# A first chunk in full f32, its residual and bias summed by TensorE, and a new order of steps, in a gated recurrence with a routed attention behind it

## The chip, the cores and the metric

The kernel runs on all 8 cores of one Trainium2 chip. Each core takes two of the sixteen sequences and all of the weights, and no core talks to another. The time is the device time of the slowest core in microseconds, as the median of several executions. Engines are named as in the profile: PE is TensorE (PEld its weight loads), DVE is VectorE, ACT is ScalarE, POOL is GpSimd, SP is SyncE, which issues the transfers.

## The reference

For every sequence of 1024 tokens and 256 channels, with all of it in f32:

```
u = x @ Wi.T + bi
g = sigmoid(x @ Wg.T + bg)
h[t] = g[t] * h[t-1] + (1 - g[t]) * u[t]                # over time
x1 = layernorm(x + h @ Wo.T + bo)                       # no scale, no shift, eps 1e-5

xn = x1 / max(|x1|, 1e-12)   (per token)
sn = sim / max(|sim|, 1e-12) (per expert, 8 experts)
logits = xn @ sn - sigmoid(gates)
mask = logits > 0, or the two highest where none is
q, k, v = sum over experts e of mask[t, e] * (x1 @ proj[e])      # 256 -> 128 each
o = softmax(causal(q k' / sqrt(128))) v
w = softmax over the masked experts of relu(logits)
y = layernorm(x1 + sum over e of mask * w[t, e] * (o @ o_proj[e]))
```

## The kernel before

The 2048 tokens of a core are cut in five **chunks**: chunks 0 and 1 are the two halves (256 tokens) of the first 512, chunks 2, 3 and 4 have 512 tokens each. A chunk passes through these steps, whose names stand in the table of steps.

- `x_split`: ACT rounds the transposed input to a high part `xh`, and DVE (chunks 0, 3, 4) or POOL (chunks 1 and 2, lines 1243 to 1248) subtracts it to get the low part `xl`. `w_prep` does the same with the three mixer weights (the low part of the output weight is POOL's, line 1239).
- `gate`, `inp`: PE projects in three passes of rounded f32 (high by high, low by high, high by low, line 539). `tanh` on ACT, `scan_in` and `scan` on DVE give `hbuf`, and `h_split` splits it in `xh` and `xl` again.
- `x1_sum`: PE multiplies `h` by the output weight, again in three passes. `x_bias` (POOL, line 1254) has meanwhile added the bias to the residual in `x1`. `x1_add` (DVE, lines 979 and 982) adds the sum to it and takes the statistics. `ln` aggregates them on DVE (line 993), then POOL adds eps (line 1261) and raises to the power -0.5 (line 1263). `ln_apply` (DVE, line 1000) normalizes.
- `norm_root`: POOL multiplies the variance by 256 and takes its root (lines 1268 and 1270), DVE makes the reciprocal of the norm from it. `x1_turn` transposes `x1` on PE (line 599), ACT and DVE split the result in `x1t`. `logits` on PE, then `route_mask` on DVE, a chain of 13 small instructions from line 1042 to line 1066, then `mask_turn`: a transpose on PE (line 620) and a copy to `maskt` by DVE (line 1074).
- The mask must reach all partitions. For chunk 0 that is done on PE and ACT (`spread`, lines 630 and 790). For the others `maskt` is stored to DRAM (`mask_rows`, line 515) and loaded back as `mk` (`mask_load`, line 524).
- `mask c e` (DVE, line 1116) multiplies `x1t` by the mask of expert e, and `qkv c e o` adds expert e's share to the projection o (0, 1, 2 for q, k, v) in six matmuls of f16 pairs. The weights of these are split in halves by experts: `w_high` (ACT) and `w_low` (DVE, line 926).
- Then attention by tiles of 128 tokens (`score`, `exp`, `p_turn`, `pv`), `weigh`, `o_proj b j part` (four parts of two experts: parts 0 and 2 are added into `x1` by DVE, line 1181, parts 1 and 3 are scaled by ACT and added by POOL, line 1281), `tile_end` (DVE: adds the two, statistics), and `fin b j n`: POOL adds eps (line 1287) and takes the root (line 1289), DVE normalizes n tiles (line 1200), SP stores.

**What sets the order.** Each engine runs its own program, in the order of one table, `STEPS`, written out by hand: `walk` goes through it and issues on each engine the part that the step has there. Engines meet only at semaphores, so the place of a step in the table fixes what is queued behind what on each engine. Which PSUM bank a step uses, and whom it waits for there, follows from the same table. Transfers are issued by SP in one queue: mixer weights, transposed input of chunks 0 and 1, small inputs, `bias_o`, the input `x` of the first 512 tokens, transposed input of chunk 2, then the large weights. `keep_warm` is four matmuls of 512 columns whose result nobody reads.

## Time and profile before

| | us |
|---|---|
| median of 3 runs | 277.32 (277.24 to 279.08) |
| the profiled execution, its own time | 276.9 |
| its span on the slowest core (core 6) | 275.2 |
| spans of the eight cores | 272.0 to 275.2 |
| PE busy | 257.9 (94%) |
| DVE busy | 214.6 (78%) |
| ACT busy | 104.9 (38%) |
| POOL busy | 79.3 (29%) |

The time of the execution is its longest span and what lies around it, here 1.7 us. A busy PE is not a PE at its peak: matmuls overlap in the records and the clock can be at either of two levels, so PE's share is read together with the granted clock. By the chain of waits, 80% of the span goes through PE.

### The profile page before, as it was taken

How to read it: one execution, taken by the hardware profiler on the slowest of the kernel's cores; microseconds unless marked ns; L12 is line 12 of the kernel's file. 1: busy time of each engine (PE TensorE's matmuls, PEld its weight loads, DVE VectorE, ACT ScalarE, POOL GpSimd, SP SyncE). 2: the span in 40 equal slices, each digit the busy share in tenths (PEclk: the TensorE clock that was granted, in tenths of full speed). 3: DMA queues.
4: the chain of work that ended last, by engine and by line, in shares of the span. 5: the costliest groups of instructions: out<-in, count | busy, mean ns of one | idle time of the engine just before them, and what ended most of it. 6: DMA issues, size and time to landing. Idle time of an engine off the chain costs nothing.

```text
span 275.2 us, 4589 instructions; the slowest of 8 cores (272.0 to 275.2 us)
## 1 busy us (share of the span) xinstructions
PE 257.9 (94%) x1607; PEld 157.4 (57%) x1607; DVE 214.6 (78%) x487; ACT 104.9 (38%) x222; POOL 79.3 (29%) x110
## 2 busy tenths in 40 slices
PE   8768899899999999999999999999999999999980
PEld 2655679778987465555557464444554444556640
DVE  2688987979889979969779866589866858676785
ACT  1755463322151143514543342133434224445640
POOL 4286061007100030073001321233305453310574
PEclk9995979999999999999999999999999999999998
DMA  5889930232017000230000000411000011002001
GB/s 112 197 233 274 289 102 2 43 77 37 2 26 207 0 0 2 61 93 2 2 0 0 2 0 4 114 40 64 14 2 0 0 34 45 0 1 79 1 21 57
DMA packets 12886, 15.41 MB, mean 56 GB/s; under 512 B 1472, under 2 KB 9024, under 8 KB 12864
## 3 DMA queue, kind: packets, MB, share of 16 engines
q1 hardware_dynamic: 12864, 15.12, 20.8%
q8 instruction: 13, 0.21, 0.3%
q14 instruction: 9, 0.07, 0.1%
HBM read 12.99 MB, written 2.13 MB: 55 GB/s over the span
## 4 chain that ended last, share of the span: by engine, by line
PE 80%; DVE 8%; DMA 5%; POOL 2%; issue 2%; ACT 1%; SPq 0%; POOLq 0%; DVEq 0%; ACTq 0%
PE banks L539 73%; PE banks L675 3%; DMA p<-w_mixer 2%; DVE x L1181 2%; DMA mask_rows<-maskt 1%; PE banks L599 1%; DMA mk<-mask_rows 1%; POOL x L1254 1%; DVE hbuf L960 1%; DVE xm L1116 1%; PE banks L654 1%; POOL sim_n L1232 1%; PE banks L563 1%; DVE wqkv L926 1%; DVE st L1191 0%
## 5 line engine op out<-in xcount | busy, mean ns | idle before, releaser
L539 PE MATMUL banks<-xm,wqkv 128*128 128x512 f16 (+1 forms) x720 | 134.6, 338 | 0.5 <-DVE xm L1116 0.4
L539 PEld LDWEIGHTS banks<-xm,wqkv 128*128 128x128 f16 x720 | 69.5, 98 | 51.8 <-issue 1.9
L1281 POOL TENSOR_TENSOR side<-side,tmp 128x256 f32<-128x256 f32 x48 | 38.5, 802 | 117.0 <-ACT tmp L869 114.2
L539 PE MATMUL banks<-wo_e,a 128*128 128x512 f16 x192 | 46.5, 379 | 0.1
L1116 DVE TENSOR_TENSOR xm<-x1t,mk 128x2048 f16<-128x2048 f16 (+1 forms) x40 | 40.0, 1032 | 0.5 <-DMA mk<-mask_rows 0.5
L1181 DVE SCALAR_TENSOR_TENSOR x<-banks,cw,x 128x256 f32<-128x256 f32 x64 | 30.8, 482 | 5.2 <-PE banks L539 2.0
L539 PEld LDWEIGHTS banks<-wo_e,a 128*128 128x128 f16 x192 | 18.4, 98 | 20.9 <-issue 0.7
L539 PE MATMUL banks<-xh,wr 128*128 128x512 f32 (+1 forms) x80 | 24.1, 391 | 6.0 <-POOL xl L1247 3.4
L869 ACT ACTIVATE tmp<-banks,cw 128x256 f32<-128x256 f32 x48 | 20.6, 472 | 16.2 <-issue 8.0
L837 ACT ACTIVATE pt<-banks 128x512 f16<-128x512 f32 (+3 forms) x24 | 11.8, 490 | 35.7 <-PE banks L675 26.3
L1146 DVE TENSOR_TENSOR pt<-banks,pt 128x512 f16<-128x512 f32 (+3 forms) x24 | 13.3, 552 | 13.4 <-ACT pt L837 13.4
L1261 POOL TENSOR_TENSOR vp<-mv,epsilons 128x4 f32<-128x4 f32 (+1 forms) x5 | 2.1, 419 | 61.9 <-DVE mv L993 61.9
L539 PEld LDWEIGHTS banks<-xh,wr 128*128 128x128 f32 x80 | 14.3, 203 | 9.3 <-issue 6.1
L869 ACT ACTIVATE side<-banks,cw 128x256 f32<-128x256 f32 x16 | 7.6, 474 | 28.2 <-issue 13.3
L824 ACT ACTIVATE p<-banks,negmax 128x128 f32<-128x128 f32 (+7 forms) x16 | 11.8, 741 | 10.5 <-DVE negmax L1136 10.4
L539 PE MATMUL banks<-xl,wr 128*128 128x512 f32 (+1 forms) x40 | 14.9, 371 | 0.0
L1136 DVE TENSOR_REDUCE negmax<-banks 128x1 f32<-128x128 f32 (+7 forms) x16 | 12.0, 752 | 3.4 <-PE banks L668 3.1
L539 PE MATMUL banks<-qk 128*128 128x512 f16 (+3 forms) x72 | 13.9, 326 | 0.0
L539 PE MATMUL banks<-pt,v 128*128 128x128 f16 (+3 forms) x126 | 12.8, 257 | 0.0
L539 PE MATMUL banks<-wr,xh 128*128 128x256 f32 x64 | 12.1, 289 | 0.5 <-DVE maskt L1074 0.4
L675 PE MATMUL banks<-ident,p 128*128 128x128 f32 x72 | 11.9, 274 | 0.0
L539 PEld LDWEIGHTS banks<-pt,v 128*128 128x128 f16 x126 | 9.0, 98 | 4.6 <-issue 0.9
(140 smaller groups left out, 325.4 us busy)
## 6 DMA issues: line engine op xcount, KB each, us to landing
mk<-mask_rows SPq DMA_DIRECT2D x12, 256.0 KB, 4.8
x<-x SPq DMA_DIRECT2D x4, 512.0 KB, 9.3
y<-x SPq DMA_DIRECT2D x3, 512.0 KB, 2.9
pt<-o_proj SPq DMA_DIRECT2D x1, 1024.0 KB, 8.5
hbuf<-xt SPq DMA_DIRECT2D x4, 256.0 KB, 5.2
p<-w_mixer SPq DMA_DIRECT2D x3, 256.0 KB, 6.2
xm<-xt SPq DMA_DIRECT2D x4, 128.0 KB, 5.0
xm<-xt SPq DMA_DIRECT2D x2, 256.0 KB, 9.8
```

Source lines behind the costliest of these rows:

```text
L539: r = pe.matmul(dst, lhsT=w, rhs=m, start=first and n == 0, stop=last and n == len(pairs) - 1)
L563: r = pe.matmul(bank_of("keep_warm", n), lhsT=identb[:, :], rhs=identb[:, :].unsqueeze(1).to_broadcast([P, UT, P]), start=True, stop=True)
L599: r = pe.transpose(bank_of("x1_turn", c, k)[:, n * P:(n + 1) * P], x1[:, g, k * P:(k + 1) * P], ident[:, :])
L675: r = pe.transpose(bank_of("p_turn", b, j, part)[:, n * P:(n + 1) * P], p32[:, j % 2, kt * P:(kt + 1) * P], ident[:, :])
L824: act.activation(p32[:, j % 2, 0:w], bank_of("score", b, j)[:, 0:w], ACT.Exp, bias=negmax[:, g:g + 1], accum_out=psums[:, g:g + 1]).then_i ...
L837: act.activation(pt[:, 0, UT * part:UT * part + n, (j % UT) * P:(j % UT + 1) * P], bank_of("p_turn", b, j, part)[:, 0:n * P].rearrange("p ...
L869: act.activation(dst, bank_of("o_proj", b, j, part)[:, i * C:(i + 1) * C], ACT.Copy, scale=cw[:, j, 2 * part + i:2 * part + i + 1]).then_i ...
L1116: dve.tensor_tensor(xm[:, e, :, tok], x1t[:, u % X1T_RING, :, tok], mk[:, e // 2, e % 2, tok].unsqueeze(1).to_broadcast([P, 2 * KC, tok.st ...
L1136: dve.reduce_max(negmax[:, g:g + 1], bank_of("score", b, j)[:, 0:w], AX.X, negate=True).then_inc(sem("max_found"), 1)
L1146: dve.tensor_tensor(dst[:, 1], bank_of("p_turn", b, j, part)[:, 0:n * P].rearrange("p (n q) -> p n q", n=n), dst[:, 0], ALU.subtract).then ...
L1181: dve.scalar_tensor_tensor(x1[:, NT * b + j, :], bank_of("o_proj", b, j, part)[:, i * C:(i + 1) * C], cw[:, j, 2 * part + i:2 * part + i + ...
L1281: pool.tensor_tensor(side[:, j % 2, :], side[:, j % 2, :], tmp[:, n % TMP_RING, :], ALU.add).then_inc(sem("side_added"), 1)
```

## The change

Four things change.

1. **Chunk 0 in full f32.** `gate`, `inp` and `x1_sum` of chunk 0 take the raw weights and inputs in full f32, one matmul where three were. Its `x_split` and `h_split` are gone. In `x1_sum` PE also adds the bias (a matmul of one row of ones by the bias) and the residual (the transposed input by the identity), so `x_bias 0` and the addition of `x1_add 0` are gone: DVE takes the statistics from PSUM, and `ln_apply 0` reads PSUM. SP loads only the second half of the first 512 tokens of `x`.
2. **One POOL instruction per norm.** DVE adds eps to the variance, and POOL only takes the power, in `ln`. In `norm_root` the factor 256 moves as 16 into a DVE instruction that was there already. In `fin` DVE adds eps for the last four tiles alone.
3. **What waits changes with it**: `x_load` and the counts of the split signals are one chunk lower, and the scans of chunk 2 wait for `x1_sum 0`.
4. **All steps stand in a new order.**

What the order does on the engines is shown at three places, each as the rows before and the rows of the change. The waits of an instruction stand in brackets.

**POOL, from the split of chunk 1 to the first normalization.** `xl` is the low part of the transposed input, `x` the residual, `vp` the variance with eps, `rs` its inverse root, `nroot` the root. Before:

```order
L1247 TENSOR_TENSOR xl<-xm,xh 128x256 [waits xh_ready] x2
L1239 TENSOR_TENSOR wr<-p,wr 128x512 [waits w_high]
L1232 TENSOR_TENSOR sim_n<-sim_n,roots 128x8 [waits free7]
L1254 TENSOR_TENSOR x<-x,bias_o 128x512 [waits bias_o_loaded,x_loaded0] x2
L1247 TENSOR_TENSOR xl<-xm,xh 128x512 [waits xh_ready] x2
L1261 TENSOR_TENSOR vp<-mv,epsilons 128x2 [waits ln_stats]
L1263 TENSOR_TENSOR rs<-vp,roots 128x2 [waits ln_var]
L1268 TENSOR_TENSOR vp<-mv,channels 128x2
L1270 TENSOR_TENSOR nroot<-vp,roots 128x2 [waits ln_var]
```

The change:

```order
L1304 TENSOR_TENSOR xl<-xm,xh 128x256 [waits xh_ready] x2
L1289 TENSOR_TENSOR sim_n<-sim_n,roots 128x8 [waits free7]
L1296 TENSOR_TENSOR wr<-p,wr 128x512 [waits w_high]
L1304 TENSOR_TENSOR xl<-xm,xh 128x512 [waits xh_ready] x2
L1320 TENSOR_TENSOR rs<-vp,roots 128x2 [waits ln_var]
L1313 TENSOR_TENSOR x<-x,bias_o 128x512 [waits bias_o_loaded,x_loaded0]
L1325 TENSOR_TENSOR nroot<-mv,roots 128x2
```

Both additions of the bias have left the way of chunk 2's split and of the first root: one is gone, the other stands behind the root, which is one instruction instead of two.

**DVE, from the first mask to the second half of the input of chunk 2.** `maskb` is the end of `route_mask 0`, `maskt` its transpose, `wqkv` with 1024 columns a `w_low`, `xm` with 4x256 one `mask 0 e`. Before:

```order
L1066 SCALAR_TENSOR_TENSOR maskb<-rt 128x2x8 [waits mask_step]
L926 SCALAR_TENSOR_TENSOR wqkv<-xm,wqkv 128x1024 [waits qkv_high]
L1074 CAST maskt<-banks 32x128 [waits full5]
L979 TENSOR_TENSOR x<-banks,x 128x512 [waits xb_ready,full4]
L982 BN_STATS st<-x 128x6 [waits free4]
L982 BN_STATS st<-x 128x6
L1116 TENSOR_TENSOR xm<-x1t,mk 128x4x256 [waits mask_spread] x4
L993 BN_AGGR mv<-st 128x2 [waits ln_partial,consts]
L993 BN_AGGR mv<-st 128x2
L1116 TENSOR_TENSOR xm<-x1t,mk 128x4x256 [waits w_lows,mask_spread]
L926 SCALAR_TENSOR_TENSOR wqkv<-pt,wqkv 128x1024 [waits qkv_high]
```

The change:

```order
L1028 TENSOR_TENSOR x<-banks,x 128x512 [waits xb_ready,full4]
L1031 BN_STATS st<-x 128x6 [waits free4]
L1031 BN_STATS st<-x 128x6
L1129 CAST maskt<-banks 32x128 [waits full5]
L964 SCALAR_TENSOR_TENSOR wqkv<-xm,wqkv 128x1024 [waits qkv_high] x2
L1171 TENSOR_TENSOR xm<-x1t,mk 128x4x256 [waits mask_spread] x4
L1171 TENSOR_TENSOR xm<-x1t,mk 128x4x256 [waits w_lows,mask_spread]
L1042 BN_AGGR mv<-st 128x2 [waits ln_partial,consts]
L1042 BN_AGGR mv<-st 128x2
L1045 TENSOR_SCALAR vp<-mv 128x2 [waits ln_stats]
L1135 TENSOR_SCALAR rt<-rt 128x16 [waits mask_ready]
```

`x1_add 1` now comes before the copy of the transposed mask, and two `w_low` behind it (before, one stood in front of the copy and one earlier still); then the five instructions of `route_max 0` (the first is the last row; before, they came behind all qkv steps of chunk 0). On PE, `gate 2 1` has gone from before `logits 0` to behind `spread`, `x1_sum 1 0` from behind `logits 0` to before it, and the eight matmuls of `keep_warm` stand together behind `logits 0`, where before four of them preceded `x1_turn 0`.

**DVE, in the last four tiles.** `cw` is the end of `weigh 3`, `a` a low part of the attention output of one tile, `x<-x,mv,rs` a normalization of a finished tile, `x<-banks,cw,x` an addition of two experts. Before:

```order
L1169 SCALAR_TENSOR_TENSOR cw<-gw,pinv 128x32 [waits side_scaled,sum_inverted]
L1156 SCALAR_TENSOR_TENSOR a<-banks,a 128x128 [waits ah_ready]
L1181 SCALAR_TENSOR_TENSOR x<-banks,cw,x 128x256 [waits main_added,full4,weighed]
L1181 SCALAR_TENSOR_TENSOR x<-banks,cw,x 128x256 [waits main_added]
L1146 TENSOR_TENSOR pt<-banks,pt 128x4x128 [waits pth_ready]
```

The change:

```order
L1224 SCALAR_TENSOR_TENSOR cw<-gw,pinv 128x32 [waits side_scaled,sum_inverted]
L1258 TENSOR_SCALAR x<-x,mv,rs 128x256 [waits fin_rstd]
L1258 TENSOR_SCALAR x<-x,mv,rs 128x256 x3
L1211 SCALAR_TENSOR_TENSOR a<-banks,a 128x128 [waits ah_ready]
L1236 SCALAR_TENSOR_TENSOR x<-banks,cw,x 128x256 [waits main_added,full4,weighed]
```

The four normalizations of `fin 1 0 4`, which stood several steps earlier, now stand between `weigh 3` and the work of tile 5.

The diff, with two or three lines of the table of steps and the rest cut to its core:

```diff
+ROOT_C = 16.0
+RAW = 0
...
-    h_split 1 1 | route_mask 0 | x1_sum 1 0 | keep_warm 1 | w_high 1 0 | w_low 1 0 | mask_turn 0 | spread 0 | spread 1 |
...
-qkv 4 7 2 | p_turn 1 6 0 | v_turn 3 | score 1 7 | p_turn 1 6 1 | pv_tile 4 | exp 1 7 | weigh 3 | pv_tile 5 |
...
+    x1_turn 0 0 | sim_norm 3 | x1_turn 0 1 | tanh 2 0 | x1_sum 1 0 | sim_norm 4 | logits 0 | keep_warm 0 | keep_warm 1 |
...
+qkv 4 7 2 | p_turn 1 6 0 | v_turn 3 | score 1 7 | p_turn 1 6 1 | pv_tile 4 | exp 1 7 | weigh 3 | fin 1 0 4 | pv_tile 5 |
...
         bank = (early if c < 3 else later)[name][n]
+        if (name, c) == ("x1_sum", RAW):
+            signal, reads = "x1_ready", 2
         if c in (0, 2) and name in ("gate", "inp"):
...
+        def last_tiles(b, j):
+            return b == B - 1 and j >= UT
...
             def load_x(u):
                 b, h, tok, t4 = unit(u)
-                sp.dma_start(x1[:, tiles(u), :], x[b, tok, :].rearrange("(j p) c -> p j c", p=P)).then_inc(sem(f"x_loaded{u}"), 16)
+                own = tiles(u)
+                if u == CHUNKS[RAW][0]:
+                    tok, own = slice(CHUNKS[RAW][2], tok.stop), slice(SPREAD_T, own.stop)
+                sp.dma_start(x1[:, own, :], x[b, tok, :].rearrange("(j p) c -> p j c", p=P)).then_inc(sem(f"x_loaded{u}"), 16)
...
             def project(name, which, c, m):
-                if c == 0:
+                bank_ready(pe, (name, c, m))
+                if c == RAW:
+                    pe.wait_ge(sem(f"w_loaded{which}"), 16)
+                    pe.wait_ge(sem(f"xt_loaded{c}"), 32)
+                    for k in range(KC):
+                        r = pe.matmul(bank_of(name, c, m)[:, 0:tok.stop - tok.start], lhsT=w_raw[:, which, k, m * P:(m + 1) * P],
+                                      rhs=x_raw(u)[:, k, tok], start=k == 0, stop=k == KC - 1)
+                    r.then_inc(full_signal(name, c, m), 1)
+                    return
+                if c == RAW + 1:
                     pe.wait_ge(sem("w_split"), 1 if name == "gate" else 2)
-                bank_ready(pe, (name, c, m))
                 for k in range(KC):
...
             def x1_sum(c, g):
                 u, at, _ = chunk(c)
-                wait(pe, "hl_ready", KC * (c + 1))
-                if c == 0:
-                    pe.wait_ge(sem("out_w_split"), 1)
+                if c == RAW:
+                    wait(pe, "scanned", KC * (c + 1))
+                    pe.wait_ge(sem(f"w_loaded{OUT_W}"), 16)
+                else:
+                    wait(pe, "hl_ready", KC * c)
+                    if c == RAW + 1:
+                        pe.wait_ge(sem("out_w_split"), 1)
                 bank_ready(pe, ("x1_sum", c, g))
...
                     tok = slice(at.start + (2 * g + t) * P, at.start + (2 * g + t + 1) * P)
-                    pairs = [(xs, w) for k in range(KC) for w, xs in split(
-                        lambda s: wr[:, s, OUT_W, k, :], lambda s: (xh, xl)[s][:, u % 2, k, tok])]
-                    r = passes(bank_of("x1_sum", c, g)[:, t * C:(t + 1) * C], pairs)
+                    if c == RAW:
+                        pe.wait_ge(sem("bias_o_loaded"), 16)
+                        dst = bank_of("x1_sum", c, g)[:, t * C:(t + 1) * C]
+                        pe.matmul(dst, lhsT=ones[0:1, :], rhs=bias_o[0:1, :], start=True, stop=False)
+                        for k in range(KC):
+                            pe.matmul(dst[:, k * P:(k + 1) * P], lhsT=x_raw(u)[:, k, tok], rhs=ident[:, :], start=False, stop=False)
+                        for k in range(KC):
+                            r = pe.matmul(dst, lhsT=hbuf[:, k, tok], rhs=w_raw[:, OUT_W, k, :], start=False, stop=k == KC - 1)
+                    else:
+                        pairs = [(xs, w) for k in range(KC) for w, xs in split(
+                            lambda s: wr[:, s, OUT_W, k, :], lambda s: (xh, xl)[s][:, u % 2, k, tok])]
+                        r = passes(bank_of("x1_sum", c, g)[:, t * C:(t + 1) * C], pairs)
                 r.then_inc(full_signal("x1_sum", c, g), 1)
...
-                    wait(dve, "hh_ready", KC * FIRST_CHUNK[u])
+                    wait(dve, "hh_ready", KC * (FIRST_CHUNK[u] - 1))
+                    if u == 1:
+                        bank_full(dve, "x1_sum", RAW, 0)
...
             def h_split(c, m):
-                wait(dve, "hh_ready", KC * c + m + 1)
+                if c == RAW:
+                    wait(dve, "scanned", KC * c + m + 1)
+                else:
+                    wait(dve, "hh_ready", KC * (c - 1) + m + 1)
                 if c in CARRIED:
...
                     dve.tensor_copy(hlast[:, m:m + 1], hbuf[:, m, tok.stop - 1:tok.stop]).then_inc(sem("carried"), 1)
+                if c == RAW:
+                    return
                 dve.tensor_tensor(xl[:, u % 2, m, tok], hbuf[:, m, tok], xh[:, u % 2, m, tok].bitcast(f32),
...
             def x1_add(c, g):
...
                 bank_full(dve, "x1_sum", c, g)
-                wait(dve, "xb_ready", c + 1)
+                if c == RAW:
+                    for i in range(2):
+                        dve.bn_stats(st[:, t.start + i, :], bank_of("x1_sum", c, g)[:, i * C:(i + 1) * C]).then_inc(sem("ln_partial"), 1)
+                    return
+                wait(dve, "xb_ready", c)
                 first = t.start + 2 * g
...
                 r.then_inc(sem("ln_stats"), 1)
+                wait(dve, "ln_stats", c + 1)
+                dve.tensor_scalar(vp[:, c % 2, 0:t.stop - t.start], mv[:, t, 1], EPS, None, ALU.add).then_inc(sem("ln_var"), 1)
...
             def ln_apply(c):
...
                 for g in range(t.start, t.stop):
-                    dve.tensor_scalar(x1[:, g, :], x1[:, g, :], mv[:, g, 0:1], rs[:, g:g + 1],
-                                      ALU.subtract, ALU.mult).then_inc(sem("x1_ready"), 1)
+                    if c == RAW:
+                        dve.tensor_scalar(x1[:, g, :], bank_of("x1_sum", c, 0)[:, g * C:(g + 1) * C], mv[:, g, 0:1], rs[:, g:g + 1],
+                                          ALU.subtract, ALU.mult).then_inc(sem("x1_ready"), 1)
+                    else:
+                        dve.tensor_scalar(x1[:, g, :], x1[:, g, :], mv[:, g, 0:1], rs[:, g:g + 1],
+                                          ALU.subtract, ALU.mult).then_inc(sem("x1_ready"), 1)
...
                 wait(dve, "norm_step", 3 * c + 1)
-                dve.tensor_scalar(rnorm[:, 1, 0:n], rnorm[:, 0, 0:n], NORM_FLOOR, UP, ALU.max, ALU.mult).then_inc(sem("norm_step"), 1)
+                dve.tensor_scalar(rnorm[:, 1, 0:n], rnorm[:, 0, 0:n], NORM_FLOOR / ROOT_C, ROOT_C * UP, ALU.max, ALU.mult).then_inc(sem("norm_step"), 1)
                 wait(dve, "norm_step", 3 * c + 2)
...
                 dve.bn_aggr(mv[:, g, :], st[:, g, :]).then_inc(sem("fin_stats"), 1)
+                if last_tiles(b, j):
+                    wait(dve, "fin_stats", g + 1)
+                    dve.tensor_scalar(vp2[:, g:g + 1], mv[:, g, 1:2], EPS, None, ALU.add).then_inc(sem("fin_var"), 1)
...
             def ln(c):
...
-                wait(pool, "ln_stats", c + 1)
-                pool.tensor_tensor(vp[:, 0, 0:n], mv[:, t, 1], epsilons[:, 0:n], ALU.add).then_inc(sem("ln_var"), 1)
-                wait(pool, "ln_var", 2 * c + 1)
-                pool.tensor_tensor(rs[:, t], vp[:, 0, 0:n], roots[:, E:E + n], ALU.pow).then_inc(sem("ln_rstd"), 1)
+                wait(pool, "ln_var", c + 1)
+                pool.tensor_tensor(rs[:, t], vp[:, c % 2, 0:n], roots[:, E:E + n], ALU.pow).then_inc(sem("ln_rstd"), 1)
...
             def norm_root(c):
...
-                pool.tensor_tensor(vp[:, 1, 0:n], mv[:, t, 1], channels[:, 0:n], ALU.mult).then_inc(sem("ln_var"), 1)
-                wait(pool, "ln_var", 2 * c + 2)
-                pool.tensor_tensor(nroot[:, t], vp[:, 1, 0:n], roots[:, 0:n], ALU.pow).then_inc(sem("norm_rooted"), 1)
+                pool.tensor_tensor(nroot[:, t], mv[:, t, 1], roots[:, 0:n], ALU.pow).then_inc(sem("norm_rooted"), 1)
...
             def fin(b, j, n):
...
                 at = slice(NT * b + j, NT * b + j + n)
-                pool.tensor_tensor(vp2[:, at], mv[:, at, 1], epsilons[:, 0:n], ALU.add).then_inc(sem("fin_var"), n)
+                if not last_tiles(b, j):
+                    pool.tensor_tensor(vp2[:, at], mv[:, at, 1], epsilons[:, 0:n], ALU.add).then_inc(sem("fin_var"), n)
                 wait(pool, "fin_var", NT * b + j + n)
```

## Rows read from the trace of the kernel before

**Rows 1.** The page: busy tenths and granted clock in 40 slices of 6.9 us.

```profile
PE   8768899899999999999999999999999999999980
...
PEclk9995979999999999999999999999999999999998
```

**Rows 2.** Stretches: us; busy of PE, PEld, DVE, ACT, POOL; clock, DMA share, GB/s.

```profile
18.00:21.50 3.50, 0.12 (x2) 0.00 (x0) 3.47 (x8) 1.25 (x3) 3.50 (x4) 0.83 0.84 235
21.50:27.00 5.50, 5.45 (x15) 3.46 (x16) 4.81 (x16) 3.43 (x5) 3.70 (x5) 0.50 0.95 275
30.00:33.60 3.60, 2.45 (x25) 1.51 (x23) 3.46 (x13) 0.50 (x2) 0.00 (x0) 1.00 0.99 279
33.60:37.20 3.60, 3.60 (x14) 2.39 (x12) 3.60 (x10) 3.60 (x7) 0.55 (x1) 0.55 0.82 259
32.40:54.00 21.60, 20.90 (x176) 17.58 (x176) 18.61 (x42) 10.62 (x16) 5.36 (x5) 0.92 0.24 71
62.60:254.00 191.40, 191.02 (x1155) 109.56 (x1156) 151.80 (x332) 68.21 (x152) 46.68 (x56) 1.00 0.11 29
```

**Rows 3.** Timeline, start: start us, us, instruction, count, idle before it.

```profile
17.52 2.62 POOL L1254 TENSOR_TENSOR x<-x,bias_o 128x512 f32<-128x512 f32 x2
...
18.55 1.15 ACT L751 ACTIVATE xh<-xm 128x512 fp32r<-128x512 f32 x2 [1.84 <-DMA xm<-xt]
...
20.08 2.57 POOL L1247 TENSOR_TENSOR xl<-xm,xh 128x512 fp32r<-128x512 f32 x2
...
21.55 1.19 PE L539 MATMUL banks<-xh,wr 128*128 128x512 f32 x2 [3.44 <-POOL xl L1247]
...
22.60 0.58 POOL L1261 TENSOR_TENSOR vp<-mv,epsilons 128x2 f32<-128x2 f32 x1
...
23.27 1.09 POOL L1263 TENSOR_TENSOR rs<-vp,roots 128x2 f32<-128x2 f32 x1
...
24.26 1.93 PE L563 MATMUL banks<-identb 128*128 128x512 bf16 x4
```

**Rows 4.** Chain of waits: start us, us, instruction, count.

```profile
10.15 1.69 PE banks L539 x12
...
158.60 0.87 PE banks L599 x8
```

**Rows 5.** Timeline, first router and first masks.

```profile
29.04 0.17 DVE L1042 TENSOR_TENSOR rt<-banks,rnorm 128x16 f32<-128x16 f32 x1 [0.33 <-PE banks L539]
...
32.41 0.20 DVE L1074 CAST maskt<-banks 32x128 f16<-32x128 bf16 x1
...
36.14 1.08 PE L539 MATMUL banks<-xm,wqkv 128*128 128x256 f16 x4
```

**Rows 6.** Groups of DVE from 32.4 to 54 us: count, busy us, mean ns.

```profile
L926 DVE SCALAR_TENSOR_TENSOR wqkv<-xm,wqkv 128x1024 f16<-128x1024 f32 x3 | 3.6, 1213 | 0.0
...
L979 DVE TENSOR_TENSOR x<-banks,x 128x512 f32<-128x512 f32 x1 | 0.7, 669 | 0.0
...
L982 DVE BATCH_NORM_STATS2 st<-x 128x6 f32<-128x256 f32 x2 | 0.8, 418 | 0.0
...
L1045 DVE TENSOR_TENSOR rt<-rt,gate_sb 128x16 f32<-128x16 f32 x1 | 0.2, 174 | 0.0
```

**Rows 7.** Chain of waits, from the second mask to its use.

```profile
54.53 3.89 DMA mask_rows<-maskt
...
61.90 0.70 DVE xm L1116
```

**Rows 8.** Timeline, last four tiles.

```profile
255.59 1.00 DVE L1181 SCALAR_TENSOR_TENSOR x<-banks,cw,x 128x256 f32<-128x256 f32 x2 [0.94 <-issue]
...
262.26 0.56 POOL L1289 TENSOR_TENSOR rs<-vp,roots 128x1 f32<-128x1 f32 x1
...
271.43 0.18 DVE L1194 BATCH_NORM_AGGREGATE mv<-st 128x2 f32<-128x6 f32 x1
...
272.62 0.41 DVE L1200 TENSOR_SCALAR x<-x,mv,rs 128x256 f32<-128x256 f32 x1 [0.71 <-POOL rs L1289]
```

263 lines of the change are left out of this document (135 added, 128 removed).

## The prediction, made before the changed kernel ran

> **What bounds the kernel now.** I read the busy tenths first, then stretches, then the timeline where PE is not full. The page has PE at 9 tenths or more nearly everywhere from the tenth slice on, and less in the first nine and the last two; the clock row has its low digits, 5 and 7, in the same early slices [rows 1]. From 62.6 to 254 us PE is busy for 191.0 of 191.4 us at full clock [rows 2]: nothing that another engine does there can shorten the time, and only less or more matmul work, or a new wait, can move it. So the change is worth what it does ahead of 62.6 us and behind 254 us.
>
> Ahead of it PE waits twice, and each wait costs a second time. In 18.0 to 21.5 us PE is busy for 0.12 of 3.5 us, and the clock is at its lower level (0.50, 1.2 instead of 2.4 GHz) for the 5.5 us after it; a shorter starvation, 2.45 of 3.6 us busy from 30 us on, is followed by a clock of 0.55 for 3.6 us [rows 2]. The first wait is POOL's: two additions of the bias (2.62 us) stand ahead of the two splits of chunk 2 (2.57 us), whose input had been there for ACT since 18.55; PE resumes at 21.55, runs `gate 2 0` and four idle matmuls at half clock to 24.26 + 1.93 = 26.19, and only then turns `x1` [rows 3]. From there a chain leads to the first mask (`maskt` at 32.41) and to the first qkv matmuls at 36.14 [rows 5]. In 32.4 to 54 us DVE has 18.6 us of work in 21.6 [rows 2]; its end is the second mask, and the trip of that mask through DRAM (store issued 54.53, first product 61.90 and 0.70 long) is what qkv of chunk 1 starts after, at 62.6 [rows 7].
>
> **The start.** POOL's two bias additions are no longer in front. The input of chunk 2 lands up to 256 KB / 235 GB/s = 1.1 us sooner, as half of the load ahead of it is gone [rows 2]; ACT's first half needs 0.58 (half of 1.15), so POOL can start between 18.0 and 19.1 [rows 3]. I take 18.6, and the two splits end at 21.2. Then only the power stands before the normalization (1.09; the 0.58 of the addition on POOL is gone [rows 3], a DVE instruction of some 0.17, the size of the small one in [rows 6], takes its place earlier). Root at 22.3, first normalized tile at 22.8, and PE turns `x1` at 22.8 where it did at 26.19: **-3.4 us**.
>
> Does full f32 eat this? 12 passes of 256 columns took 1.69 us, 0.14 each; a full f32 matmul of 256 columns costs no less. From above: the transposes, f32 data of 128 columns, take 0.87 / 8 = 0.11 each [rows 4], and if each of the two halves of an f32 matmul runs at their pace, 256 columns cost 2 x 2 x 0.11 = 0.44. Projections: 8 x 0.44 = 3.5 against 24 x 0.14 = 3.4, nothing. `x1_sum 0`: 8 equivalents of 256 columns (two tiles of bias, two half-width identities, two products), 3.5 against 12 x 0.14 = 1.7, so +1.8 at most and a gain of 0.6 at least price. Before, PE was through by 18.1 [rows 2]; it would be through at 17.5 to 19.9, less some 0.5 because chunk 0 waits for no split. I take the dear end, as the transposes are the only f32 operands of that size in the trace. Statistics (2 x 0.42 [rows 6]) and small ones end near 20.8, and POOL is busy until 21.2: hidden, with 0.4 us to spare. If POOL were free sooner, this would become the path.
>
> The Trainium skill (FP8 and Floating Point Precision, TensorE Precision Notes) says that true FP32 goes through the array in four passes. By it `x1_sum 0` alone has 8 x 4 passes against 12, which speaks against the change; four passes at full clock come out at the dear end above, and no row here shows such a matmul of size. By the cheap end or by this one the sum is the same, as long as POOL's splits end later.
>
> **To the first mask.** Between turning `x1` and the router PE did the transposes, `gate 2 1` and the logits in 29.04 - 26.19 = 2.85 us. Now `x1_sum 1 0` (12 x 0.14 = 1.7) is there in place of `gate 2 1`, at full clock; I keep 2.75. Router at 25.6; it had 32.41 - 29.04 = 3.37 us to the copy of `maskt` [rows 5], 2.35 of them its own chain of small instructions: to 27.95. Behind it `x1_add 1` (0.67 + 2 x 0.42 = 1.5, less overlap 1.4 [rows 6]) precedes the copy of `maskt`, where a part of one `w_low`, the other 1.03, did: `maskt` at 29.4, **-3.0 us**. POOL's bias addition for chunk 1 has moved behind the root and is half of 2.62 us long [rows 3]; the root of the norm behind it is due at the router, 2 us later. The eight idle matmuls (1.8 us) and `inp 2 0` fill PE while DVE routes.
>
> **To the second mask.** DVE had 18.6 us of work in this stretch. Out goes `x1_add 1`, 1.4; in come two `w_low` (2 x 1.21), the five of `route_max 0` (5 x 0.17) and an addition of eps (0.17) [rows 6]: 18.6 - 1.4 + 2.4 + 0.9 + 0.2 = 20.7, so DVE gets no pause any more. From 29.4 that gives 50.1 instead of 54.0 (half a microsecond ahead of the store [rows 7]); PE waits for DVE some four times on the way (second `v` weights, masks 5 and 6, the mask's transpose), 0.4 to 0.6 us each, and I add 0.6 where DVE waits back. The second mask is ready at 50.7: **-3.3**. Its trip of 7.4 us, `h_split 2` and the load of chunk 3's input keep their distances, and PE has 8.4 us of work (`x1_sum 2`, four qkv, `gate 3 0`, `inp 3 0`) to cover it. So qkv of chunk 1 starts at 59.4, **-3.2 us**. If the clock does not fall a second time, PE keeps up; that is part of this figure.
>
> **The long stretch.** The same matmuls at the same clock, 191 us: 0. PE is full, and DVE, at 151.8 of 191.4 us [rows 2], has a fifth to spare in the mean.
>
> **The last tiles.** DVE is what ends the kernel. `fin 1 0 4` now puts four normalizations (4 x 0.41, with overlap 1.35 to 1.64 [rows 8]) between `weigh 3` and tile 5. DVE had been idle for 0.94 there [rows 8] and for some 0.4 behind it, so 0 to 0.3 is left. `fin 1 4` stands behind two instead of four additions (0.5 each), and its root is ready at 262.26 + 0.56 = 262.82 however early DVE comes [rows 8]: a wait of some 0.6. DVE adds eps for four tiles, 4 x 0.15 (0.17 in [rows 6], less overlap). Out goes POOL's addition in the last chain, which took 271.61 to 272.62 with the power and the ways between [rows 8]; I take a third, -0.35. Sum **+0.9**, between 0 and +1.5.
>
> **The sum.** -3.2 + 0.9 = -2.3 us. Against the profiled execution: 276.9 - 2.3 = 274.6 us; the median of the runs is 0.4 above it, so 277.3 - 2.3 = **275.0 us**.
>
> **The rivals.**
>
> *A, the sum as it stands*, 275.0 (274.2 to 276.2 with its own bounds): 0.45.
>
> *B, the front gives more, or the end costs nothing.* At 18.0 us instead of 18.6 POOL is through 0.6 sooner; the end at 0 instead of +0.9. -3.2 - 0.6 = -3.8: 273.5. For it: every one of DVE's pauses in the end may swallow more. Against: the root of tile 4 hangs on POOL, which did not change. 0.2.
>
> *C, the chain runs into a new wait, or the clock falls once more.* If PE's pauses while DVE routes (27 to 32 us) end in the lower clock as they did, 3.6 us of PE at half, 1.8 us of work is lost: -0.5, 276.8. The same comes out if the f32 `x1_sum` is late by 1.8 us. 0.23.
>
> *D, slower.* PE is fed by a DVE without pause from 37 to 51 us, and stops some four times for half a microsecond. Before, PE busy for 2.45 of 3.6 us from 30 to 33.6 was followed by a clock of 0.55 [rows 2]. If the clock falls twice here, PE loses half of 5.5 and of 3.6 us, 4.6 us, or twice the half of 5.5, 5.5 us: -3.2 + 0.9 + 4.6 to 5.5 = +2.3 to +3.2, 279.6 to 280.5. It decides from the second such stretch of 0.5 in the clock row on; one alone is C. Against it: behind the early slices the clock row of before stays at 9 [rows 1], through three pauses of PE of 0.4 to 0.6 between 50 and 60 us. 0.12. The Trainium skill (TensorE: Matmul & The Clock Gate, HAM oscillation — how this bites in real kernels) describes kernels whose array drops to the lower clock between bursts again and again, and counts half of the time spent there as lost; by that rule the new order, with more and shorter pauses, would be this rival.
>
> **Range and chances.** A and B reach down to 273.2, C up to 277.3, D to 280.5. 273.0 to 278.6 leaves out D and a little of B. This kernel's measurements tell 1% (2.8 us) from no change. Faster by over 1% is below 274.5: B and a third of A, 0.36. Slower by over 1% is above 280.1: half of D, and some for a wait in the long stretch that I don't see, 0.08. Within 1%: 0.56.
>
> **What would show it.** PE turns `x1` near 22.8; the clock of the stretch before it is 1.0, not 0.5. `maskt` is written at 29.4, the second mask ends near 50.7, DVE has no pause between. qkv of chunk 1 starts at 59.4. From there to the last f16 products of `v` nothing changes in length. In the end the four normalizations stand where the 0.94 of idle time was, and the last one starts 0.9 us later, counted from `weigh 3`, than before. It is wrong if `x1_sum 0` ends behind 20.4, if the clock row has a second 5 between 30 and 52 us, or if PE waits anywhere from 60 to 250 us.

## The result and the profile after

The changed kernel takes **279.94 us** (median of 20 runs, 278.47 to 304.18) where the kernel before takes 277.02 on the same chips. The ratio is 1.0106, 95% interval 1.0081 to 1.0131: 1.1% slower, where 275.0 was forecast. (Executions in which a whole die ran at a lower clock reach up to 304 us; the ratios leave them out.) The profiled execution took 279.75 us; its slowest core has a span of 278.0 us, all eight 274.5 to 278.0 (before 272.0 to 275.2).

In the page of after the clock row has one low digit in its early slices, a 7 in the fourth, where [rows 1] had a 5 there and a 7 in the sixth. The busy row of TensorE (PE) has 7s in the seventh and thirteenth slice, where [rows 1] had 9s:

```profile
PE   7897997999997999999999999999999999999970
...
PEclk9997999999999999999999999999999999999996
```

The stretches that answer to [rows 2] (us; busy of PE, PEld, DVE, ACT, POOL; clock, DMA share, GB/s):

```profile
18.00:21.50 3.50, 3.20 (x15) 1.94 (x13) 3.22 (x6) 0.97 (x4) 3.50 (x3) 1.00 1.04 292
21.50:27.00 5.50, 4.28 (x26) 3.56 (x27) 3.46 (x18) 2.63 (x6) 2.87 (x3) 0.78 1.01 287
...
32.40:54.00 21.60, 18.38 (x155) 14.75 (x154) 20.90 (x47) 10.20 (x16) 4.71 (x3) 1.00 0.11 36
62.60:254.00 191.40, 189.32 (x1133) 107.88 (x1132) 151.22 (x324) 66.35 (x146) 44.02 (x50) 1.00 0.10 26
```

The starvation of 18.0 to 21.5 us is gone (3.20 busy instead of 0.12). The clock still falls on this core: it is at its lower level for 3.4 us from 24.5 us on (0.78 in the second row). On the other seven cores it stays at 1.00 through the start. But from 32.4 to 54 us PE is busy for 2.5 us less than before, and the long stretch, full before, has 2.1 us of idle time. The timeline shows where (start us, us, instruction, count, idle before it):

```profile
18.42 3.07 POOL L1304 TENSOR_TENSOR xl<-xm,xh 128x512 fp32r<-128x512 f32 x2
...
18.98 1.38 DVE L1015 TENSOR_TENSOR xl<-hbuf,xh 128x256 fp32r<-128x256 f32 x1
20.54 0.76 DVE L1023 BATCH_NORM_STATS2 st<-banks 128x6 f32<-128x256 f32 x2 [0.18 <-PE banks L620]
...
21.93 0.94 POOL L1320 TENSOR_TENSOR rs<-vp,roots 128x2 f32<-128x2 f32 x1 [0.44 <-DVE vp L1045]
...
23.61 0.91 PE L633 MATMUL banks<-ident,x 128*128 128x128 f32 x4 [1.10 <-DVE x L1052]
...
27.50 0.17 DVE L1097 TENSOR_TENSOR rt<-banks,rnorm 128x16 f32<-128x16 f32 x1 [1.29 <-PE banks L552]
...
31.16 0.21 DVE L1129 CAST maskt<-banks 32x128 f16<-32x128 bf16 x1
...
39.45 2.35 POOL L1313 TENSOR_TENSOR x<-x,bias_o 128x1024 f32<-128x1024 f32 x1
40.16 2.72 DVE L964 SCALAR_TENSOR_TENSOR wqkv<-xm,wqkv 128x1024 f16<-128x1024 f32 x1
...
43.46 1.21 DVE L964 SCALAR_TENSOR_TENSOR wqkv<-xm,wqkv 128x1024 f16<-128x1024 f32 x1
...
85.94 3.50 DVE L1171 TENSOR_TENSOR xm<-x1t,mk 128x2048 f16<-128x2048 f16 x3 [2.81 <-DMA mk<-mask_rows]
...
87.22 1.04 PE L552 MATMUL banks<-xm,wqkv 128*128 128x512 f16 x4 [1.52 <-DVE xm L1171]
```

Two things are to be seen. The same VectorE (DVE) instruction takes 1.21 us at 43.46 and 2.72 at 40.16, where GpSimd's (POOL's) addition of the bias lies beside it: it ends at 42.88, 1.08 us after that addition. And at 85.94 DVE waits 2.81 us for the third mask's load, and PE 1.52 us behind it.

Four marks cut every execution into five pieces. The table has their medians over the eight cores of one execution, in us, from the timelines. The ratio goes by the slowest core of many executions, so the two need not agree in full. The marks are: copies of the first, second and third mask (`maskt`), the weights of the last four tiles (`cw`), DVE's end.

| kernel | first mask | to the second | to the third | to cw | to the end | ratio to before, 95% |
|---|---|---|---|---|---|---|
| before | 32.4 | 21.2 | 22.9 | 175.9 | 18.8 | 1 |
| **changed** | 30.7 | 22.5 | 23.3 | 177.3 | 20.2 | 1.0106 (1.0081-1.0131) |
| code, order of before | 30.5 | 22.4 | 23.0 | 176.5 | 19.4 | 1.0023 (0.9982-1.0064) |
| last part back | 30.6 | 22.5 | 23.3 | 176.7 | 19.4 | 1.0101 (1.0036-1.0167) |
| logits first | 33.4 | 22.5 | 23.3 | 176.5 | 20.2 | 1.0162 (1.0089-1.0235) |
| bias held, new order | 30.5 | 21.0 | 24.8 | 176.5 | 20.2 | 1.0073 (1.0028-1.0117) |
| the same, held longer, last part back | 30.3 | 21.0 | 26.4 | 177.2 | 19.4 | 1.0113 (1.0079-1.0147) |
| code, order of before, bias held to 52 us | 31.0 | 20.4 | 25.0 | 176.5 | 19.4 | 1.0058 (1.0030-1.0086) |
| norm alone | 32.3 | 22.4 | 22.9 | 175.9 | 18.8 | 1.0079 (1.0048-1.0111) |
| raw start alone | 30.5 | 20.3 | 22.9 | 176.0 | 19.4 | 0.9964 (0.9936-0.9992) |
| the same, epsilon back | 31.0 | 20.3 | 22.9 | 176.2 | 18.8 | 0.9961 (0.9921-1.0000) |
| the same, x load late | 32.3 | 21.9 | 22.9 | 175.9 | 18.8 | 0.9941 (0.9908-0.9974) |
| code, order of before, short hold | 31.8 | 20.5 | 23.0 | 176.5 | 19.4 | 0.9945 (0.9909-0.9981) |
| new order, two instructions | 31.3 | 22.6 | 23.1 | 176.6 | 20.2 | 1.0023 (0.9991-1.0054) |
| **short hold, epsilon back** | 31.5 | 20.5 | 23.0 | 176.5 | 18.8 | 0.9926 (0.9891-0.9960) |
| new order, two instructions, last part back | 30.7 | 22.6 | 23.2 | 177.0 | 18.8 | 0.9977 (0.9936-1.0018) |

For the changed kernel the pieces give -1.7 + 1.3 + 0.4 + 1.4 + 1.4 = +2.8 us, close to the measured loss of 2.9. The last stretch has the same length on all eight cores within 0.03 us; the first mask varies by 1 to 6 us between them (in the short hold one core is 8.4 us behind the median). In the kernel before, the 21.2 us to the second mask lie between two groups: four cores have 20.3, and the four whose clock was at its lower level for 3.4 us from 33 or 34 us on have 21.9.

### The profile page after: what moved, and what is told of

Its sections match the earlier page's. It is cut to its first block, busy times and chain, and to the rows that moved or that the text cites. A ratio compares the mean times of both kernels' runs of the same rounds, so it can differ in the third digit from the quotient of the medians.

```text
span 278.0 us, 4575 instructions; the slowest of 8 cores (274.5 to 278.0 us)
## 1 busy us (share of the span) xinstructions
PE 258.5 (93%) x1607; PEld 156.9 (56%) x1607; DVE 219.0 (79%) x491; ACT 103.3 (37%) x218; POOL 73.7 (27%) x94
## 4 chain that ended last, share of the span: by engine, by line
PE 72%; DVE 14%; DMA 5%; POOL 3%; issue 2%; ACT 2%; SPq 1%; POOLq 0%; DVEq 0%; ACTq 0%
PE banks L552 67%; PE banks L709 3%; DVE wqkv L964 2%; DMA mk<-mask_rows 2%; DMA bias_ig<-b_mixer 2%; DVE xm L1171 2%; DVE x L1236 1%; DVE hbuf L1000 1%; PE banks L633 1%; POOL xl L1304 1%; DMA mask_rows<-maskt 1%; POOL side L1336 1%; PE banks L688 1%; DVE x L1244 1%; DVE st L1246 0%
## 5 line engine op out<-in xcount | busy, mean ns | idle before, releaser
L1336 POOL TENSOR_TENSOR side<-side,tmp 128x256 f32<-128x256 f32 x48 | 37.6, 783 | 114.3 <-ACT tmp L907 111.6
L1171 DVE TENSOR_TENSOR xm<-x1t,mk 128x2048 f16<-128x2048 f16 (+1 forms) x40 | 41.2, 1065 | 3.4 <-DMA mk<-mask_rows 3.4
L907 ACT ACTIVATE tmp<-banks,cw 128x256 f32<-128x256 f32 x48 | 20.5, 470 | 17.4 <-issue 12.5
L1320 POOL TENSOR_TENSOR rs<-vp,roots 128x4 f32<-128x4 f32 (+1 forms) x5 | 4.7, 938 | 67.4 <-DVE vp L1045 67.4
L552 PE MATMUL banks<-xh,wr 128*128 128x512 f32 (+1 forms) x64 | 19.6, 390 | 1.3 <-POOL xl L1304 0.9
L907 ACT ACTIVATE side<-banks,cw 128x256 f32<-128x256 f32 x16 | 7.6, 473 | 31.3 <-PE banks L552 16.5
L552 PEld LDWEIGHTS banks<-xh,wr 128*128 128x128 f32 x64 | 10.9, 188 | 4.3 <-POOL xl L1304 1.4
L552 PE MATMUL banks<-xl,wr 128*128 128x512 f32 (+1 forms) x32 | 11.7, 365 | 0.0
```

Of the source, the lines that this page charges most:

```text
L552: r = pe.matmul(dst, lhsT=w, rhs=m, start=first and n == 0, stop=last and n == len(pairs) - 1)
L907: act.activation(dst, bank_of("o_proj", b, j, part)[:, i * C:(i + 1) * C], ACT.Copy, scale=cw[:, j, 2 * part + i:2 * part + i + 1]).then_i ...
L1171: dve.tensor_tensor(xm[:, e, :, tok], x1t[:, u % X1T_RING, :, tok], mk[:, e // 2, e % 2, tok].unsqueeze(1).to_broadcast([P, 2 * KC, tok.st ...
L1320: pool.tensor_tensor(rs[:, t], vp[:, c % 2, 0:n], roots[:, E:E + n], ALU.pow).then_inc(sem("ln_rstd"), 1)
L1336: pool.tensor_tensor(side[:, j % 2, :], side[:, j % 2, :], tmp[:, n % TMP_RING, :], ALU.add).then_inc(sem("side_added"), 1)
```

## The experiments

**All the code, the order of before.** Only the table `STEPS` is exchanged.

> All of the change's code (first projections and first residual sum in raw f32, bias added by TensorE, one GpSimd instruction per norm, epsilon on VectorE in the last tiles), with the order list of the kernel before. Theory ORDER (the loss of 2.9 us is made by the new order: about +1.4 in the last tiles, +1.5 at the masks of chunk 2, and a front gain of which only 0.8 is left): the code alone costs nothing, and the run comes out at 275.5 to 277.5, with no wait for the masks of chunk 2 and a last stretch (weights of the last four tiles to the end) of 18.6 + 0.6 = 19.2 us at most, against 20.0 in the changed kernel. Rival CODE (raw f32 at a clock that falls, and more VectorE instructions): 279 to 280.5, since then the order is not what cost.

The ratio is 1.0023. Its interval holds 1 and lies below that of the changed kernel, so the order is part of the loss, and CODE falls; the 278.4 us are above what ORDER gave as well. The gain at the first mask (1.9 us) is gone by the second: 22.4 us between them. The timeline of core 0 has the reason, again beside POOL's addition:

```profile
37.73 2.34 POOL L1293 TENSOR_TENSOR x<-x,bias_o 128x1024 f32<-128x1024 f32 x1
37.78 2.77 DVE L1035 TENSOR_SCALAR x<-x,mv,rs 128x256 f32<-128x256 f32 x2
...
41.26 0.66 PE L613 MATMUL banks<-ident,x 128*128 128x128 f32 x4 [1.87 <-DVE tmp L961]
```

**The last part put back** (from `qkv 4 4 2` on).

> The changed kernel with the part of the order list from the fifth step of the last chunk's v projections (qkv 4 4 2) to the end put back as it was before. Theory ORDER: in the trace VectorE goes from the weights (cw) to its end in 20.0 us against 18.6 before; the four normalisations of fin 1 0 4 (1.38 us) now stand inside this stretch, and tile_end 1 6 stands behind the last o_proj. Put back: 19.2 us in this stretch and about 1.2 us less in all, so a ratio to the changed kernel of 0.9955 (278.7 beside 279.9), a ratio to the kernel before of 1.006. Rival LATE (the tail is only as late as TensorE and the epsilon instructions on VectorE make it): under 0.4 us gained.

The last stretch fell by 0.84 us, from 20.19 to 19.35, as expected; the ratio, 1.0101 with an interval of 1.3%, can't show so little. The other 0.58 us over 18.77 is found below.

**Logits first.**

```diff
-x1_turn 0 1 | tanh 2 0 | x1_sum 1 0 | sim_norm 4 | logits 0 | keep_warm 0 | keep_warm 1 |
+x1_turn 0 1 | tanh 2 0 | sim_norm 4 | logits 0 | keep_warm 0 | keep_warm 1 | x1_sum 1 0 |
```

> The changed kernel with one step moved on TensorE: the second chunk's x1_sum 1 0 (12 f32 matmuls, 24.27 to 26.8 us at the half clock) goes from ahead of logits 0 to behind the last keep_warm. Theory QUEUE: VectorE waited 1.29 us for the logits (27.50) with x1t complete at 25.6, so the router starts at about 26.2 and the first mask is copied at about 29.9 instead of 31.16; VectorE has no pause from there to the second mask, which comes 1.0 to 1.3 us earlier (53.68 to about 52.5), and TensorE's long stretch starts as much earlier. In the time of the whole: 0 to 1.2 us, since the masks of chunk 2 come by DMA. Rival CLOCK: the keep-warm matmuls come earlier and x1_sum 1 0 later, the sum is ready only behind the router, its VectorE steps wait for it, and the second mask comes no earlier than 53.3.

It made the first mask 2.7 us later (33.4 instead of 30.7). The router gains almost nothing: from the turning of `x1` to it seven cores of the changed kernel take 2.9 or 3.05 us, and all eight of this one 2.9. On core 1 of the changed kernel, at full clock, DVE waits 0.28 us for the logits:

```profile
26.27 0.17 DVE L1097 TENSOR_TENSOR rt<-banks,rnorm 128x16 f32<-128x16 f32 x1 [0.28 <-PE banks L552]
```

The 1.29 us above are those of the one core whose clock had fallen. On core 1 with the logits first the router starts at 26.43, PE has nothing to do ahead of the logits, the clock falls to the lower level, and DVE waits 3.72 us for the sum, with the first mask's copy queued behind:

```profile
24.00:27.00 3.00, 1.67 (x18) 0.91 (x19) 2.05 (x12) 2.71 (x6) 0.73 (x2) 0.72 1.05 303
27.00:30.00 3.00, 2.94 (x9) 1.12 (x8) 1.60 (x9) 1.75 (x2) 0.00 (x0) 0.50 1.03 320
```

```profile
26.43 0.17 DVE L1077 TENSOR_TENSOR rt<-banks,rnorm 128x16 f32<-128x16 f32 x1 [0.29 <-PE banks L532]
...
32.43 0.69 DVE L1008 TENSOR_TENSOR x<-banks,x 128x512 f32<-128x512 f32 x1 [3.72 <-PE banks L532]
```

The clock fell on seven of the eight cores here, and on one of eight in the changed kernel. Even on the core that kept it (core 0), the mask came 7.6 us behind the turning of `x1` instead of 6.6, since DVE waits 0.95 us for the sum there. So `x1_sum 1 0` ahead of the logits costs next to nothing and keeps PE at work.

**The bias addition held**, in the new order (first with `"mask_ready", 2`, then with the next and the last part back), and in the order of before:

```diff
             def x_bias(c):
...
+                if c == 2:
+                    wait(pool, "w_lows", 6)
```

> The changed kernel with one wait more on GpSimd: the addition of the bias to chunk 2's residual (128x1024 f32, 2.35 us at 39.45) waits until the second router is done (about 53 us), when VectorE has little to do. Theory CONTENTION: the weight step of VectorE that lies beside it took 2.72 us at 40.16 and 1.22 elsewhere; it falls back to 1.22, TensorE's waits for weights at 38 to 46 us (0.46, 1.17, 0.47) shrink, and the second mask comes 1.5 us earlier (53.68 to about 52.2). In the whole time 0 to 1.5 us. Rival NO CONTENTION: the step still takes over 2 us, the second mask stays at 53.2 or later, and the time changes by less than 0.3 us.

> The changed kernel in its own order, with its last part in the order of before (as in the run of that) and the bias addition of chunk 2 held until the weight halves are made (about 54 us), one step later than in the first run that held it, so that it no longer lies beside the weight step w_low 2 1. Theory CONTENTION: TensorE's waits of 1.17 us at 42 and of 0.47 us at 54.8 both go, the third mask (75.6 to 76.5 in the changed kernel) comes 0.5 to 1.2 us earlier; with 0.84 us from the last part, 1.3 to 2.0 us less than the changed kernel: ratio to the kernel before 1.003 to 1.006. Rival PE BOUND: the third mask comes no earlier, ratio 1.007 to 1.010.

> The change's code in the order of the kernel before (as in the run of that order), and the bias addition of chunk 2 on GpSimd held until the low halves of the first three weight groups are made (about 54 us). Theory CONTENTION: in the run of the old order this addition lay at 37.73 to 40.07 and the VectorE step beside it (x<-x,mv,rs, both operands in SBUF) took 2.77 us where it takes 0.74 without; TensorE waited 1.87 us behind it. Held back: the step takes 0.74, the stretch from the first mask to the second falls from 22.4 to about 20.4 us, and the time by 1 to 2 us against the old order without the hold, to a ratio of 0.993 to 0.999 to the kernel before. Rival PE BOUND: TensorE gives the 1.87 us back as other waits (as it did when the addition was held in the new order), and the ratio stays at 1.000 to 1.004.

In all three the second mask came earlier, by 1.5 us in the new order (22.5 to 21.0) and by 2.0 in the old (22.4 to 20.4): contention it is. In all three the third mask gave it back, 24.8, 26.4 and 25.0 us later instead of 23.0 to 23.3, since the addition only found other DVE work. No ratio fell by more than its interval, and those of the last two, 1.0113 and 1.0058, lie above what either of their theories gave. Core 0 of the third shows the mechanism at its barest:

```profile
52.39 2.37 POOL L1295 TENSOR_TENSOR x<-x,bias_o 128x1024 f32<-128x1024 f32 x1 [15.24 <-DVE wqkv L944]
52.41 2.37 DVE L1118 TENSOR_TENSOR rt<-rt 128x16 f32<-128x16 f32 x1
...
57.33 0.70 PE L532 MATMUL banks<-xh,wr 128*128 128x512 f32 x2 [1.79 <-DVE xl L951]
```

A DVE instruction on 16 columns, 0.18 us elsewhere, takes 2.37: exactly as long as POOL's. It is not slowed but stopped. I had expected a moved addition to be cheap from 52 us on; it is not.

**The norm alone, the raw start alone.** The first puts the one-instruction norms into the kernel before; the second takes them out of the code in the order of before:

```diff
-                wait(pool, "ln_var", c + 1)
-                pool.tensor_tensor(rs[:, t], vp[:, c % 2, 0:n], roots[:, E:E + n], ALU.pow)
+                wait(pool, "ln_stats", c + 1)
+                pool.tensor_tensor(vp[:, 0, 0:n], mv[:, t, 1], epsilons[:, 0:n], ALU.add)
+                wait(pool, "ln_var", 2 * c + 1)
+                pool.tensor_tensor(rs[:, t], vp[:, 0, 0:n], roots[:, E:E + n], ALU.pow)
```

> The kernel before with one part of the change alone: one GpSimd instruction instead of two for each of the mixer's norms (epsilon added by VectorE, the factor of the channels folded into constants); order, split passes and the last tiles as before. Theory CONTENTION: GpSimd reaches the 2.35 us bias addition of chunk 2 about 1.4 us earlier, at 38.5 instead of 39.9, and it falls on VectorE's x<-x,mv,rs (38.9 to 39.6): that step takes over 1.5 us instead of 0.74 for the pair, the second mask comes 0.5 to 1.5 us later, 277 to 279. Rival GAIN: the norms come 0.5 us earlier twice, and the kernel is 0.3 to 1 us faster, 276 to 276.8.

> The change's raw f32 start in the order of before, with two GpSimd instructions per mixer norm as before (the last four tiles' epsilon stays on VectorE). Theory CONTENTION: the bias addition falls back to where VectorE works from PSUM or waits, the stretch from the first mask to the second is 20.4 to 21.0 us instead of 22.4, while the first mask stays at 30.5 to 31.0 us on most cores (32.4 before): ratio to the kernel before 0.993 to 0.999. Rival F32 COST: the long stretch is longer by what the f32 work displaces, whatever the norm does, and the ratio is 1.001 to 1.006.

Both went the way CONTENTION said: the norm alone costs 0.8% (279.2 us, just above the 277 to 279 expected), the raw start alone gains 0.4%. In the kernel before the addition starts at 39.80, just behind the normalization (38.86, 0.74 for the pair):

```profile
38.86 0.74 DVE L1000 TENSOR_SCALAR x<-x,mv,rs 128x256 f32<-128x256 f32 x2
...
39.80 2.35 POOL L1254 TENSOR_TENSOR x<-x,bias_o 128x1024 f32<-128x1024 f32 x1
```

With the shorter norm (core 6) it starts ahead of it. Counted from the first mask, the addition comes 6.6 us after it (31.67) instead of 7.4 (32.41), and the normalization 6.7 instead of 6.5:

```profile
38.29 2.34 POOL L1256 TENSOR_TENSOR x<-x,bias_o 128x1024 f32<-128x1024 f32 x1
38.34 2.76 DVE L1002 TENSOR_SCALAR x<-x,mv,rs 128x256 f32<-128x256 f32 x2
41.02 0.74 DVE L943 SCALAR_TENSOR_TENSOR tmp<-banks,bias_ig,tmp 128x512 f32<-128x512 f32 x1
```

The pair takes 2.0 us longer, and so much is lost to the second mask: in the raw start alone seven cores have 20.3 us, in the same order and start with the shorter norm all eight have 22.4. It is not all of the 2.2 us that the norm alone costs: in its execution two cores also wait 1.3 and 1.6 us of PE for the masks of chunk 2.

**Epsilon back, and the x load late.** The raw start alone with POOL adding the last four tiles' epsilon again, and then one wait more on the DMA queue:

```diff
             def x_load(c):
                 wait(sp, "hl_ready", KC * (c - 1))
+                if c == 4:
+                    wait(sp, "xm_ready", 18)
```

> The raw f32 start in the order of before with the norms of before everywhere: as the run of the raw start alone, but the epsilon of the last four tiles is added by GpSimd again, as before. Theory TAIL: the stretch from the weights of the last four tiles to the end was 18.77 us on every core before, 19.35 with the epsilon on VectorE; it is 18.8 here, and the time 0.5 us under the raw start alone: ratio to the kernel before 0.992 to 0.997. Rival: the stretch stays at 19.2 to 19.4, since the raw start's other steps set it, and the ratio is that of the raw start alone, 0.9964.

> The kernel of the run before this one with one wait more on the DMA queue: the loads of chunk 4's x (2 of 256 KB, issued 2.7 us behind the first mask load) wait until two masks of chunk 2 are applied. Theory OWN DMA: on the cores where the masks of chunk 2 came late (the load took 6.5 us there, 4.4 elsewhere) the core's own x loads took the bandwidth; without them no core's TensorE waits for these masks (0.9 and 1.3 us on two cores in the raw start alone, 1.5 on two in the changed kernel), and the slowest core is 0.5 to 1 us faster. Rival SHARED: what delays them is the traffic of all eight cores that load at the same moment; the waits are spread as before, up to 1 us on one or two cores, and the time is the same within 0.3 us.

The last stretch fell from 19.35 to 18.77 on every core: the epsilon on DVE costs 0.58 us, the new order of the last part 0.84, together the 1.42 of the changed kernel. The time of the first is that of the raw start alone within the interval (0.9961 and 0.9964), and that of the second, 0.9941, can't be told from it either. With the x load behind, two of eight cores still wait for the masks of chunk 2 (0.6 and 0.4 us of PE; before it three, 1.0, 0.4 and 0.2). On core 4 the load is issued at 88.72, and the masks are late all the same:

```profile
79.97 1.76 SPq L520 DMA_DIRECT2D mk<-mask_rows  x4
88.72 0.81 SPq L465 DMA_DIRECT2D hbuf<-xt  x2
```

```profile
86.28 2.36 DVE L1152 TENSOR_TENSOR xm<-x1t,mk 128x2048 f16<-128x2048 f16 x2 [1.36 <-DMA mk<-mask_rows]
```

OWN DMA falls. SHARED is what is left; it was not tried by itself, and where exactly the transfers meet stays open.

**The short hold.** All of the change's code, the order of before, and the addition held until chunk 1 is normalized:

```diff
+                if c == 2:
+                    wait(pool, "x1_ready", 4)
```

> All of the change's code in the order of before, and the bias addition of chunk 2 held on GpSimd only until VectorE has normalised chunk 1 (about 38.5 us), not to 54 as in the run that held it longer. Theory CONTENTION: the addition then lies beside VectorE steps that read PSUM and beside its pause, as it did before; x<-x,mv,rs takes 0.74 us for the pair instead of 2.77, the stretch from the first mask to the second 20.3 to 20.9 us instead of 22.4, and the time is that of the raw start alone: ratio 0.994 to 0.999. Rival NORM: the one-instruction norms cost in another way (the VectorE instruction for epsilon, GpSimd's first power) and the ratio stays above 1.000.

On core 2:

```profile
37.35 0.74 DVE L961 SCALAR_TENSOR_TENSOR side<-banks,bias_ig,side 128x512 f32<-128x512 f32 x1
38.02 0.72 DVE L1035 TENSOR_SCALAR x<-x,mv,rs 128x256 f32<-128x256 f32 x2
38.66 0.74 DVE L961 SCALAR_TENSOR_TENSOR tmp<-banks,bias_ig,tmp 128x512 f32<-128x512 f32 x1
38.91 2.36 POOL L1295 TENSOR_TENSOR x<-x,bias_o 128x1024 f32<-128x1024 f32 x1 [0.92 <-DVE x L1035]
40.34 0.76 DVE L1041 TENSOR_TENSOR x1t<-banks,x1t 128x256 f16<-128x256 f32 x2 [0.95 <-ACT x1t L802]
```

The addition runs from 38.91 to 41.27. Beside it lie two steps that read PSUM (`banks`), at their full pace, and a pause of DVE. One wait on POOL turns 1.0023 into 0.9945, with intervals that just part (from 0.9982 on, and up to 0.9981).

**The new order with two instructions per norm**, then also with the epsilon and the last part as before:

> The changed kernel in its own order, with two GpSimd instructions per mixer norm as before. Theory CONTENTION: GpSimd reaches the bias addition about 1 us later (40.4 instead of 39.45), it still meets the weight steps that this order puts at 40 to 44 us, so that little changes: ratio to the kernel before 1.007 to 1.012, and the new order stays slower than the old one with the same code by 0.9 to 1.4 per cent. Rival: the norm alone made the loss in this order too, and the ratio falls to 1.000 or below.

> The new order with two GpSimd instructions per norm everywhere and the last part of the order as before: what is left of the change is the raw f32 start and the new order up to the last chunk's v projections. Theory ORDER IS THE REST: the raw start in the old order gave 0.9964 and in the new one 1.0023; of these 1.6 us the last part gives back 0.84 plus 0.58 for the epsilon (the last stretch is 18.8 us), and the remainder stays, since this order has VectorE steps with both operands in SBUF wherever the bias addition can fall: ratio 0.997 to 1.001, first to second mask still 22.5 us. Rival: the last part was all of it, ratio 0.994 to 0.997.

The first went against my expectation: 1.0023, where I expected 1.007 or more. Yet 22.6 us to the second mask are as many as in the changed kernel, and a `w_low` is still stopped (core 4):

```profile
38.82 2.35 POOL L1313 TENSOR_TENSOR x<-x,bias_o 128x1024 f32<-128x1024 f32 x1
39.26 3.00 DVE L965 SCALAR_TENSOR_TENSOR wqkv<-xm,wqkv 128x1024 f16<-128x1024 f32 x1
```

So in the new order the second instruction does not work through this contention. The piece that shrank is the third mask to `cw` (177.3 to 176.6), and PE waited on no core for chunk 2's masks, where in the changed kernel it did on four. One thing ahead of that load differs too. The load waits for the store of the third mask, 8 KB, which lands 2.2 us after its issue in the changed kernel and 1.4 us after it here. The changed kernel, then this one (core 4 of both):

```profile
77.21 0.32 SPq L528 DMA_DIRECT2D mask_rows<-maskt  x1
79.46 1.76 SPq L537 DMA_DIRECT2D mk<-mask_rows  x4
```

```profile
76.44 0.32 SPq L529 DMA_DIRECT2D mask_rows<-maskt  x1
77.82 1.76 SPq L538 DMA_DIRECT2D mk<-mask_rows  x4
```

The late landing, 2.2 to 2.8 us, is on every core of the five kernels with the new order and the one-instruction norm. In each of them a transfer of 8 KB of the program's own instructions begins 1.1 to 1.4 us behind the third mask, among the packets of the store, and in this kernel none does. That the two belong together was not tested, and 0.85 us would not be all of the 0.8%: how the two instructions give it stays open.

The second gave 0.9977, as ORDER IS THE REST said; with the same code the old order has 0.9961, and the intervals overlap. By the medians of the pieces the new order is 2.3 us slower to the second mask and 0.3 to the third.

**Both corrections together:** the change's code, the order of before, the short hold, the epsilon on POOL.

> The changed kernel's code in the order of before, with the bias addition of chunk 2 held until chunk 1 is normalised (as in the run with the short hold), and the epsilon of the last four tiles added by GpSimd as before. Theory: the two corrections add up. The last stretch is 18.8 us instead of 19.35, the stretch between the first two masks stays at 20.5, and the ratio to the kernel before is 0.990 to 0.996. Rival: the spread of the cores at the start hides 0.58 us, and the ratio is that of the short hold alone, 0.9945, or up to 0.997.

**0.9926** (0.9891 to 0.9960): 276.1 us beside 278.6 for the kernel before on that chip. It beats both kernels. That the one-instruction norm gives anything once the addition is held is not shown: with two instructions and the rest the same the ratio is 0.9961, and the intervals overlap.

## Why the prediction was wrong

The sum missed by 5 us. By the medians of the table 1.3 of it arose up to the first mask (-1.7 for -3.0), 1.6 up to the second (+1.3 for -0.3), 1.7 from there to the weights of the last tiles (+1.8 for +0.1) and 0.5 at the end (+1.4 for +0.9).

**The start**, forecast -3.4, was -2.4 on the profiled cores: `x1` turned at 23.61, not 22.8, and at 25.98 before, not at the 26.19 that I summed. Full f32 was to be hidden behind POOL with 0.4 us to spare, and it was not. `x1_sum 0` ended at 20.50, past the 20.4 that the prediction had named as a sign of being wrong: its eight products of 256 columns took 4.1 us where the dear end said 3.5. The four passes of the prediction, at the 0.14 us of a pass in its rows, give an estimate of 4.5, not the dear end, with which I had them agree. DVE's statistics waited 0.17 us for that sum on every core, and the root waited for DVE, not for POOL, which stood idle for 0.44 us in front of it. The contention was there (3.07 us for the splits instead of 2.57, and 1.38 for DVE's `xl` beside them instead of 0.42), but neither was what ended last.

**To the first mask**, -3.0 forecast, -1.25 measured (31.16), -1.7 in the median. On the seven cores at full clock it took 6.4 to 6.6 us from the turning of `x1` to the mask, and 22.8 to 29.4 were forecast, 6.6: here the whole miss is the start's. On the profiled core it took 7.6, since `x1_sum 1 0` ran at the lower clock, where I had counted 1.7 us at the full one.

**To the second mask is the step that failed.** I summed DVE's work (20.7 us) from rows in which nothing ran beside it and called the end sure because there was no pause; 22.5 us passed, 1.5 of them a `w_low` stopped by the bias addition, so the work itself was summed rightly and the stop was not in the sum. The one-instruction norm, which I booked as a pure gain of 0.58 us, is what brings that addition forward: alone it costs the kernel before 0.79%, 2.2 us, nearly as much as the whole gain I forecast. In the new order, though, the addition meets a `w_low` with either norm, so there this stop is the order's. With it, and with what was already missing at the first mask, fell the -3.2 of the front: -0.6 at the second mask on the profiled cores (53.68 beside 54.29), and -0.8 where qkv of chunk 1 starts (61.86 beside 62.65).

**The long stretch**, forecast 0, cost +1.4 in the median and more on the slowest core. I had written that only a new wait could move it and then looked for none: the load of chunk 2's masks had been just in time before (the first quarter landed at 84.62, DVE took it at 84.79) and came at 85.94 while PE came 1 us sooner. Some 0.6 us of it is on every core of each kernel that has the raw start with either the one-instruction norm or the new order, and on none that lacks that pairing. In the four of these with the old order DVE stands idle for 0.47 us, 1.9 us behind the third mask, and waits for nothing that the profile shows, which makes PE 0.4 us late; the rest, and the new order's share, were not found.

**The last tiles**, forecast +0.9 within 0 and +1.5, cost +1.42: right in kind, 0.5 too small. Taking POOL's addition of epsilon out of the last chain gave 0.06 us, not 0.35: from the last statistics to the last normalization it is 1.13 us (274.32 to 275.45) and was 1.19 [rows 8].

**The rivals.** D had the sign and the size (279.6 to 280.5) and the wrong mechanism, so its hit is luck: the clock stood at 1.00 from 30 us on. C's new wait was there, at the masks of chunk 2, but not alone. None of the four had one engine stop another.

**What row and page would have told.** The price was in the trace of before: beside the first of POOL's two additions at 17.52 [rows 3] a DVE instruction on 8 columns (17.57) takes 1.23 us, and one on 256 columns, 0.28 us at 18.72, takes 0.85 at 19.43:

```profile
17.57 1.23 DVE L904 TENSOR_SCALAR sim_n<-sim_n 128x8 f32<-128x8 f32 x1 [1.16 <-POOL sim_n L1232]
18.72 0.28 DVE L941 TENSOR_SCALAR gbuf<-gbuf 128x256 f32<-128x256 f32 x1
...
19.43 0.85 DVE L941 TENSOR_SCALAR gbuf<-gbuf 128x256 f32<-128x256 f32 x1
```

The Trainium skill (SBUF — State Buffer, Who interferes with whom) says that VectorE with two SBUF inputs, or in a mode that uses two ports, and GpSimd take one pair of ports in turn, each for a whole instruction, the other standing still. The rows above agree: 2.37 beside 2.37 us, and no loss for the steps that read PSUM (0.74 and 0.76 us beside the held addition).

## What to carry to other kernels

When one engine's queue gets shorter, ask what moves forward behind the saved time and what it will lie beside; here 0.8 us saved on GpSimd, alone, cost 2.2 us of the kernel. In this kernel a sum of VectorE's work held only where GpSimd had nothing large to read from SBUF beside it; put such work beside steps that read PSUM, or beside a pause, and hold it there with a wait. Take changes that come as one apart: of this one a part gained 0.4%, one lost 0.8%, and a single wait took that loss back.

## What was not expected of the hardware

GpSimd and VectorE do not share their way to SBUF in proportion here. A VectorE instruction on 16 columns was stopped for 2.37 us, and large ones (1.21 us alone) ended 1.08 us after GpSimd's, at 2.72 and 3.00 us. The same masks' load, 1 MB in four pieces issued within 1.8 us, was in time on every core in the execution of the kernel before; in the changed kernel VectorE waited for it on seven cores, by up to 2.8 us, and in other runs on other cores.

A store of 8 KB took 1.35 to 1.38 us from issue to landing on all 72 cores of nine of the sixteen kernels, and 2.2 to 2.8 on all 40 of the five in which a transfer of the program's instructions began among its packets. A change of the code on GpSimd and VectorE can move such a transfer, and nothing in the table of steps shows it.
